# A two-layer attention and expert kernel: one pair of tiles runs ahead, and the expert loop begins with 256 tokens

**Profile.** The page is one execution under the profiler, slowest core; times in us unless marked ns, Lnnn a source line. Parts: engine busy times, 40 slices in busy tenths (PEclk is TensorE's granted clock), DMA queues, the critical chain, the costliest instruction groups (busy, mean ns, idle before and its releaser), DMA issues.

```text
span 128.4 us, 2125 instructions
## 1 busy us (share of the span) xinstructions
PE 119.5 (93%) x698; PEld 100.0 (78%) x698; DVE 84.2 (66%) x312; ACT 55.7 (43%) x113; POOL 24.1 (19%) x32
## 2 busy tenths in 40 slices
PE   6996999999999968999999999999999968899990
PEld 6385979988898867988988989889989867757530
DVE  0868899485649984766676697738457989684010
ACT  3568415856135223253431151791411704874602
POOL 1434713504150068000000030000000114030000
PEclk9999959999999999999999999999999999999999
DMA  3999120031200000000000000000000000000022
GB/s 116 325 325 352 55 87 0 5 123 27 95 0 8 0 0 0 0 3 5 0 0 0 0 0 5 0 0 3 0 0 5 0 0 0 0 0 0 0 82 82
DMA packets 3467, 5.46 MB, mean 43 GB/s; under 512 B 385, under 2 KB 1665, under 8 KB 3458
## 3 DMA queue, kind: packets, MB, share of 16 engines
q1 hardware_dynamic: 3456, 5.34, 12.6%
q10 hardware_dynamic: 2, 0.00, 0.0%
HBM read 4.82 MB, written 0.52 MB: 42 GB/s over the span
## 4 chain that ended last, share of the span: by engine, by line
PE 84%; DVE 7%; issue 3%; ACT 2%; POOL 2%; ACTq 0%; DVEq 0%; POOLq 0%
PE expert_ps L1053 19%; PE gate_ps L1018 6%; PE gate_ps L1019 6%; PE val_ps L1021 6%; PE val_ps L1018 6%; PE val_ps L1019 6%; PE gate_ps L1021 6%; PE expert_ps L1136 3%; PE side L1136 3%; PE val_ps L912 2%; PE expert_ps L912 2%; DVE ln_stats L564 2%; PE gate_ps L929 1%; PE gate_ps L917 1%; DVE x L737 1%
## 5 line engine op out<-in xcount | busy, mean ns | idle before, releaser
L448 ACT ACTIVATE silu_g<-gate_ps 128x512 f32<-128x512 f32 x32 | 19.0, 597 | 44.2 <-PE gate_ps L1021 38.5
L1053 PEld LDWEIGHTS expert_ps<-w_sb,gated 128*128 128x128 f32 x256 | 31.0, 192 | 2.6 <-DVE x L737 1.2
L1053 PE MATMUL expert_ps<-w_sb,gated 128*128 128x128 f32 x256 | 31.3, 275 | 1.0 <-DVE x L737 1.0
L726 DVE TENSOR_TENSOR gated<-val_ps,silu_g 128x512 f32<-128x512 f32 x32 | 22.1, 690 | 11.2 <-PE val_ps L1021 8.8
L310 POOL TENSOR_TENSOR ln_rstd<-ln_var,neg_half_power 128x2 f32<-128x2 f32 (+1 forms) x12 | 10.3, 854 | 77.0 <-DVE ln_var L571 76.9
L737 DVE SCALAR_TENSOR_TENSOR x<-expert_ps,route,x 128x128 f32<-128x128 f32 x56 | 15.8, 344 | 9.1 <-PE expert_ps L1053 6.6
L1018 PE MATMUL gate_ps<-xn_hi,w_lo 128*128 128x512 f32 x32 | 14.0, 438 | 1.3 <-issue 1.3
L1019 PE MATMUL val_ps<-xn_hi,w_hi 128*128 128x512 f32 x32 | 12.7, 396 | 0.0
L1019 PE MATMUL gate_ps<-xn_hi,w_hi 128*128 128x512 f32 x32 | 12.7, 396 | 0.0
L1018 PE MATMUL val_ps<-xn_hi,w_lo 128*128 128x512 f32 x32 | 12.7, 395 | 0.0
L1021 PE MATMUL val_ps<-xn_lo,w_hi 128*128 128x512 f32 x32 | 12.6, 395 | 0.0
(11 more groups left out here) (204 smaller groups left out, 170.3 us busy)
## 6 DMA issues: line engine op xcount, KB each, us to landing
w_raw<-w SPq DMA_DIRECT2D x8, 256.0 KB, 4.5
w_sb<-w SPq DMA_DIRECT2D x8, 128.0 KB, 4.4
x_in<-x SPq DMA_DIRECT2D x2, 256.0 KB, 3.2
tw_raw<-ternary_w SPq DMA_DIRECT2D x1, 512.0 KB, 6.4
small<-pack SPq DMA_DIRECT2D x1, 334.0 KB, 3.2
small<-pack SPq DMA_DIRECT2D x1, 274.5 KB, 4.8
out<-q_six SPq DMA_DIRECT2D x1, 256.0 KB, 2.0
out<-q_six SPq DMA_DIRECT2D x2, 128.0 KB, 2.0
```

The costliest lines, as they stand in the source:

```text
L448: nc.scalar.activation(silu_g[n % SG][:, :], gate_ps[n % 2][:, :], ACT.Silu).then_inc(silu_ready, 1)
L726: nc.vector.tensor_tensor(gated[n % SW][:, :], val_ps[n % 2][:, :], silu_g[n % SG][:, :], ALU.mult).then_inc(gated_ready, 1)
L1053: last = nc.tensor.matmul(expert_bank(g, t)[:, t * P:(t + 1) * P], gated[(CHUNKS_PER_EXPERT * g + c) % SW][:, t * P:(t + 1) * P], w2_sb[:, ...
```

**Starting point.**

| | before |
|---|---|
| median of 3 runs | 130.25 us (130.1 to 130.94) |
| the profiled execution | 130.16 us, span 128.4 us, mean granted clock 0.987 |
| busy: TensorE, VectorE, ScalarE, GpSimd | 93%, 66%, 43%, 19% |
| the chain that ended last | TensorE 84%, VectorE 7%, issue 3%, ScalarE 2%, GpSimd 2% |

**Task.**

```python
x = x + focused_linear_attention(layernorm(x), ctx)   # "first attention"; keys: relu(ctx@Wk+bk)+eps, / softplus(scale), cubed, renormed
x = x + moe(layernorm(x))       # 8 experts, top 2 by router logits; h = x @ W1.T; (val * silu(gate)) @ W2.T
x = x + softmax_attention(layernorm(x), ctx)          # "second attention"
x = x + ternary_ffn(layernorm(x))
# x: (2, 512, 128), ctx: (2, 77, 128), FFN width 256 per expert, 16 heads
```

**Change tried.** The loop now runs over 18 blocks: experts 0 and 1 each take the first pair of tiles, then the second pair (256 tokens each), and the other experts and the second half take 512 tokens as before. So there are 36 chunks. On every engine the first pair's work stands ahead of the second pair's. Keys take their bias from a tile on VectorE (`row_sb` now has 77 rows), not from a matmul, and their squares and sums are done on VectorE, not on ScalarE. The rest of the second half's first attention, the second pair's last transpose, the first half's router and the query-key product of the second attention move into the loop. The layer norm of the second half is applied on ScalarE. Three of six filler groups stay, with other lengths.

```diff
-WARM = [5, 1, 3, 2, 8, 0]
+WARM = [8, 1, 2]
+FIRST = 2
+BLOCKS = ([(e, t0, t0 + TILES // 2) for t0 in (0, TILES // 2) for e in range(FIRST)]
+          + [(e, 0, TILES) for e in range(FIRST, EXPERTS)] + [(e, TILES, 2 * TILES) for e in range(EXPERTS)])
...
# GpSimd
             for k in (0, 1):
                 rstd(ln0(k, 0), *PARTS0[k][1:])
+            k_root()
             w1_rest(0)
-            k_root()
-            rstd(ln0(2, 0))
-            w1_rest(1)
             for k in (0, 1):
                 q_root(k)
-            for k in (0, 1):
-                rstd(ln0(k, 1), *PARTS0[k][1:])
+            rstd(ln0(0, 1), *PARTS0[0][1:])
+            w1_rest(1)
+            rstd(ln0(2, 0))
+            rstd(ln0(1, 1), *PARTS0[1][1:])
...
# ScalarE
             for n in range(N_CHUNKS):
                 silu(n)
                 if n == 0:
+                    xn2_whole(0)
+                    normalise(x_in[1], ln0(2, 0), (0, 1))
+                if n == 1:
+                    normalise(x_in[1], ln0(2, 0), (2, 3))
+                if n == 3:
+                    xn2_rounded(1)
+                    xn1_columns(2)
+                    xn2_whole(1)
...
# VectorE, keys
+                link(nc.vector.tensor_scalar(bias_eps[:, :], row_sb[:, 0:C], FOCUS_EPS, None, ALU.add))
+                link(nc.vector.tensor_tensor(k_sum[:, :, :], kv[:, :, 0, :], bias_eps broadcast, ALU.add))
+                divided = nc.vector.scalar_tensor_tensor(out=k_div, in0=k_sum, scalar=FOCUS_EPS, in1=gate_ps[1] broadcast, op0=ALU.max, op1=ALU.mult)
+                link(nc.vector.tensor_tensor(k_pow[:, 0, :, :], k_div[:, :, :], k_div[:, :, :], ALU.mult))
+                link(nc.vector.tensor_tensor(k_cube[:, :, :], k_pow[:, 0, :, :], k_div[:, :, :], ALU.mult))
+                link(nc.vector.tensor_tensor(k_pow[:, 1, :, :], k_cube[:, :, :], k_cube[:, :, :], ALU.mult))
+                link(nc.vector.tensor_reduce(k_sums[:, :, :], k_pow[:, :, :, :], AX.X, ALU.add))
...
# VectorE, ahead of the loop
+            ln_end(x_in[0], ln0(0, 0), *PARTS0[0][1:])
             softplus_end()
+            ln_end(x_in[0], ln0(1, 0), *PARTS0[1][1:])
+            keys()
+            values()
+            q_third(0)
+            keys_end()
+            att0_begin(0)
+            q_third(1)
+            kv_mask()
             dve.wait_ge(x_loaded[1], 16)
             ln_sums(x_in[1], ln0(2, 0))
+            att0_norm(0)
+            att0_end(0)
+            ln_begin(x1[0], ln0(0, 1), *PARTS0[0][1:])
+            att0_begin(1)
             ln_var_sum(ln0(2, 0))
+            ln_end(x1[0], ln0(0, 1), *PARTS0[0][1:])
+            att0_norm(1)
+            att0_end(1)
             xn2_rest(0)
+            ln_begin(x1[0], ln0(1, 1), *PARTS0[1][1:])
+            ln_shift_out(ln0(2, 0))
...
# TensorE
             keep_warm(expert_ps[0], WARM[0])
-            bias_rows()
             ctx0_keys_values()
+            ln_T(xn1T_ps[0], ln0(0, 0), *PARTS0[0][1:])
             inverse_row()
+            q_project(0)
+            ln_T(xn1T_ps[1], ln0(1, 0), *PARTS0[1][1:])
+            q_project(1)
             ctx1_keys_values()
...
-            ln_T(expert_ps[1], ln0(2, 0))
-            pe.wait_ge(v1_ready, 1)
-            keep_warm(val_ps[1], WARM[3])
-            q_project(2)
-            ctx1_wq_keys()
-            keep_warm(val_ps[1], WARM[4])
-            sum_squares(2)
-            att0_products(2)
-            for k in (0, 1):
-                pe.wait_ge(att0_read, k + 1)
-                ln_T(xn2T_ps[k], ln0(k, 1), *PARTS0[k][1:])
-            sum_sixths(2)
-            keep_warm(val_ps[1], WARM[5])
-            router(0)
-            for n in range(B * CHUNKS):
+            keep_warm(expert_ps[1], WARM[1])
+            pe.wait_ge(att0_read, 1)
+            ln_T(xn2T_ps[0], ln0(0, 1), *PARTS0[0][1:])
+            for n in range(N_CHUNKS):
                 chunk_up(n)
+                if n == 3:
+                    pe.wait_ge(xn2T_ready, 1)
+                    ln_T(xn1T_ps[2], ln0(2, 0))
+                    pe.wait_ge(att0_read, 2)
+                    ln_T(xn2T_ps[1], ln0(1, 1), *PARTS0[1][1:])
...
+                if n == 4:
+                    router(0)
+                if n == 5:
+                    q_project(2)
+                if n == 8:
+                    sum_squares(2)
+                if n == 9:
+                    att0_products(2)
+                if n == 9:
+                    sum_sixths(2)
...
+                if n == 21:
+                    ctx1_wq_keys()
```

More of the change, by code:

```diff
@@ L42, with added_at, last_block @@
 RAW = 4
+FIRST = 2
+BLOCKS = ([(e, t0, t0 + TILES // 2) for t0 in (0, TILES // 2) for e in range(FIRST)]
+          + [(e, 0, TILES) for e in range(FIRST, EXPERTS)] + [(e, TILES, 2 * TILES) for e in range(EXPERTS)])
+N_CHUNKS = CHUNKS_PER_EXPERT * len(BLOCKS)
+SECOND = CHUNKS_PER_EXPERT * min(b for b, (_e, t0, _t1) in enumerate(BLOCKS) if t0 >= TILES)
+ADDS = [0]
+for _e, _t0, _t1 in BLOCKS:
+    ADDS.append(ADDS[-1] + _t1 - _t0)
+def added_at(b, t):
+    return ADDS[b] + t - BLOCKS[b][1] + 1
+def last_block(t, limit=len(BLOCKS)):
+    return max((b for b in range(limit) if BLOCKS[b][1] <= t < BLOCKS[b][2]), default=None)
+LN0_ORDER = [(0, 0), (1, 0), (0, 1), (2, 0), (1, 1), (2, 1)]
 LN1_ORDER = [(0, 0), (0, 1), (1, 0), (2, 0), (1, 1), (2, 1)]
@@ L140, in build @@
         ln_var = [sb(f"ln_var_{i}", [P, TILES]) for i in LN]
+        ln_shift = sb("ln_shift", [P, TILES])
         ln_rstd = [sb(f"ln_rstd_{i}", [P, TILES]) for i in LN]
         ln_out_ring = [sb(f"ln_out_{h}", [P, TILES, C]) for h in range(B)]
-        ln_out = [ln_out_ring[h] for h, _t0, _t1 in PARTS0 + PARTS0 + [PARTS[k] for k, _which in LN1_ORDER]]
+        ln_out = [ln_out_ring[h] for h, _t0, _t1 in [PARTS0[k] for k, _which in LN0_ORDER] + [PARTS[k] for k, _which in LN1_ORDER]]
         xn1T = per_half("xn1T", [P, N_TOK])
@@ L273, in part_cols, with expert_bank, bank_mates, expert_cols @@
             return slice(PARTS[k][1] * P, PARTS[k][2] * P)
-        def expert_bank(g, t):
-            return expert_ps[(g + 1) % 2 if g == B * EXPERTS - 1 and t >= TILES // 2 else g % 2]
+        def expert_bank(b):
+            return expert_ps[b // 2 % 2 if b < 2 * FIRST else b % 2]
+        def bank_mates(b):
+            return (b, b ^ 1) if b < 2 * FIRST else (b,)
+        def expert_cols(b, i):
+            at = i + (TILES // 2 if b < 2 * FIRST and b % 2 else 0)
+            return slice(at * P, (at + 1) * P)
+        def last_part0(t1):
+            return max(k for k, (h, p0, _p1) in enumerate(PARTS0) if h * TILES + p0 < t1)
+        def width(n):
+            _e, t0, t1 = BLOCKS[n // CHUNKS_PER_EXPERT]
+            return (t1 - t0) * P
         block = ctx.enter_context(nc.Block())
@@ L430, in xn2_rounded, with normalise @@
                 h, t0, t1 = PARTS0[k]
[L431 to L438, removed]
+                copy_T(xn2_hi[h][:, cols0(k)], xn2T_ps[k][:, 0:(t1 - t0) * P], ln0(k, 1), xn2_hi_ready)
+            def normalise(src, i, tiles):
+                act.wait_ge(shift_ready, 1)
+                for t in tiles:
+                    nc.scalar.activation(ln_out[i][:, t, :], src[:, t, :], ACT.Identity, bias=ln_shift[:, t:t + 1],
+                                         scale=ln_rstd[i][:, t:t + 1]).then_inc(ln_ready[i], 1)
             def route_tanh(h):
@@ L488, in _ @@
             nc.scalar.preload_act_table_set("silu_and_others")
+            xn1_columns(0)
+            q_first(0)
             w_hi(0)
-            for k in (0, 1):
[L491 to L497, removed]
+            xn1_columns(1)
+            q_square(0)
@@ L498, in _ @@
+            q_first(1)
+            q_square(1)
             w_hi(1)
-            for k in (0, 1):
-                q_sixth(k)
+            q_sixth(0)
             ctx1_reads()
[L502 to L506, removed]
-            w_hi(2)
[L508 to L512, removed]
-            for n in range(B * CHUNKS):
+            q_sixth(1)
@@ L514, in _ @@
+            w_hi(2)
+            xn2_rounded(0)
+            for n in range(N_CHUNKS):
                 silu(n)
                 if n == 0:
-                    route_tanh(0)
-                if n in (1, 3, 5, 7, 9):
-                    w_hi(3 + n // 2)
-                if n == 11:
+                    xn2_whole(0)
[7 more added lines that the diff above has]
+                if n == 4:
+                    route_tanh(0)
+                if n == 5:
+                    q_first(2)
+                if n == 6:
+                    q_square(2)
+                if n in (7, 9, 11, 13, 15):
+                    w_hi(3 + (n - 7) // 2)
+                if n == 8:
+                    q_sixth(2)
+                if n == 16:
+                    xn2_rounded(2)
+                if n == 18:
@@ L520, in _ @@
                     xn2_whole(2)
[L521 to L524, removed]
+                if n == 19:
                     abs_sums()
                 if n == 20:
+                    route_tanh(1)
```

(194 more changed lines are left out.)

190 lines of the change are left out of this document (76 added, 114 removed).

**Outcome.** The kernel now needs 6.5% more time.

| | before | after |
|---|---|---|
| median | 130.41 us | 139.11 us (138.49 to 140.84) |
| ratio to before | 1 | 1.0647, 95% interval 1.0586 to 1.0708 |
| the profiled execution, span | 128.4 us | 136.7 us (138.49 us in all) |
| mean granted clock | 0.987 | 0.938 |
| busy: TensorE, VectorE, ScalarE, GpSimd | 93%, 66%, 43%, 19% | 88%, 64%, 41%, 18% |

The change made the kernel about 8.5 us slower. The forecast was slower by 2.35 us with a range up to 135.4 us, so the way was right and the size wrong.

The account below looks back on a forecast made before the run. TensorE was taken to bound the loop, so added work costs its full length and only an earlier start pays. Sum: 130.25 - 3.6 + 5.3 + 1 = 132.9 us; predicted 132.6 us, range 129.0 to 135.4.

Parts of the forecast that it names:

- The moved work: Second half's transposes, projection, sums, products, the router and small pieces, put into the expert loop: about 5.3 us at full length.
- The start of the loop: Ahead of the expert loop: first matmul near 21.2 us, where the loop started at about 25.9 us before.
- effective start: Loop start counting the first matmul's low part, waiting on VectorE until about 22.7 us: 22 to 22.5, gaining 3.6 us.
- the first pair's reciprocal deviation: Layer norm ahead of the loop: ended at 19.82 us before, expected at about the same time, near 20.
- this order: On GpSimd, the first pair's deviation still stands behind the second pair's root; no separate time given.
- The clock: Short 256-token chunks leave TensorE gaps and fewer fillers may leave the clock low at the start: about 1 us more.
- The tail: The kernel's tail stays as it is; no time added.
- strongest way to the other side: First pair's deviation 2.5 us earlier, loop effectively near 19, kernel about 128.5 us; faster by over 1% given 0.18.

**Why the prediction had the direction right and the size wrong.**

The measured time is about 8.5 us above the kernel before (ratio 1.0647), where 2.35 us were forecast. The main cause is this: 5.2 us of work was put into a loop in which TensorE has no slack, the loop began only 1.27 us earlier (at 24.47 us, 25.74 before), and its first chunks and its middle lost further time. The moved work was forecast. What was not forecast, or priced too low, are three losses: a late start, a low clock and two waits. They come to about 7 us: with GpSimd's subtractions moved, TensorE kept busy ahead of the loop by filler matmuls, and the second half's transposes and router one chunk later, the same changed kernel took 132.09 us and not 138.89. That is close to the 132.6 us that was forecast, but for another kernel than the one the forecast was made for.

- **The moved work: right.** The forecast put 5.3 us of transposes, projection, sums, products and router into the loop at full price. The trace shows 5.2 us, and with 2.6 us of it issued twice all that followed came 2.87 us later.
- **The start of the loop: the step that failed first.** The forecast had the first matmul near 21.2 us and an effective start, with the wait for the low part of the tokens counted in, at 22 to 22.5 us: a gain of 3.6 us. The first matmul came at 24.47 us, its low part at 25.57 us. The forecast had put the first pair's reciprocal deviation at about the same time as before, near 20 us, and 1.2 us behind it for normalising, transposing and rounding; nothing in it allowed for a GpSimd instruction holding up one of VectorE. The deviation came at 21.89 us and those steps took 2.6 us. The change had put GpSimd's 1.26 us subtractions beside two steps of VectorE on this path, and each lost about 1 us: the key features took 1.48 us for 0.48, the normalisation 1.53 us for 0.60. With only these subtractions moved, both went back to 0.48 and 0.60 us, the loop began at 22.90 us, and the kernel took 137.92 us. The Trainium skill, page "SBUF — State Buffer", section "Who interferes with whom", says that VectorE and GpSimd share a pair of ports which one instruction holds to its end, and that a `tensor_scalar` can be among those that need it. The trace agrees: 1.28 us for a 0.28 us instruction, which ended only after GpSimd's had. Moving the subtractions gave back 1.57 of the 3.3 us by which the first matmul was late. The rest no run took apart. Two things in the rows bear on it. GpSimd's root for the keys took 1.20 us, 0.69 before, in every run of the changed kernel. And with the subtractions moved, the first pair's variance was ready at 19.53 us, but GpSimd did the second pair's root first (19.88 us, 0.69 us long) and the normalisation began at 21.28 us; the forecast had named this order without a price.
- **The clock: named, and priced too low.** The forecast gave 1 us for clock and gaps together. Ahead of the loop TensorE now stood still for 3.26 us and more, and its granted clock was 0.50 (1.2 GHz) from 12.8 to 29.3 us. With fillers in the idle stretches the clock was 1.00, the loop began 1.28 us earlier (each pair's products took 0.73 us and not 1.31), the first four chunks took 4.42 us and not 5.61, and the kernel took 137.40 us. Of the 4.42 us about 1.5 are waits and not work, so clock and gaps together cost 2.7 us in these chunks alone. The Trainium skill, page "TensorE: Matmul & The Clock Gate", section "What's actually happening", says that a throttled clock is the default and that activity lifts it. The trace agrees: 0.54 in these chunks without the fillers, 1.00 with them.
- **Two waits in the middle of the loop: not in the forecast at all.** It took TensorE's work there as the only limit. The second half's chain of attention and layer norm now runs inside the loop on VectorE, GpSimd and ScalarE and ended too late for the chunk behind which TensorE takes it up: 1.43 us for the normalised tiles and 1.10 us for the copied columns. The deviation itself was ready at 59.65 us, about when the first wait began; VectorE's normalisation stood in its list behind an addition and that chunk's multiplication and began at 60.74 us. With the transposes and the router one chunk later on TensorE both waits were gone, the stretch up to the query-key product was 3.3 us shorter, and the kernel took 135.87 us. The waits also cost a second time: when the loop began earlier, by GpSimd's order or by fillers, the clock fell to 0.53 to 0.62 right behind them and about 1.6 us of the gain was lost.
- **The tail: right.** From the last down matmuls to the end it is 26.60 us, 26.95 us before.

The sum for the loop, from its first matmul to its last down matmuls, is 85.63 us (24.47 to 110.10) against 75.71 us before (25.74 to 101.45): 9.9 us more. Of that, 5.2 us is moved work, 1.2 us the clock in the first four chunks, about 1.5 us their waits (4.42 us at the full clock, where 24 matmuls at 0.12 us are 2.9 us; most of it is the wait for the low part), and 3.3 us the middle of the loop; a gap of 1.30 us that the kernel before had in its loop is gone. That gives 9.9 us. The terms come from different runs, so the exact match is partly luck. Less the 1.27 us of the earlier start and 0.35 us in the tail it is 8.3 us, the difference of the two spans.

Even mended, the kernel is 1.45% slower than before, by the same balance that the forecast drew: the loop begins 3.1 us earlier (22.68 against 25.74 us) and is 5.4 us longer (81.14 us, 22.68 to 103.82, against 75.71), of which 5.2 us is moved work. The forecast's strongest way to the other side, a deviation 2.5 us earlier, did not come about: it came 2.1 us later.

**What to carry to other kernels.**

Where one engine already works without a gap, moving work into its stretch costs that work's length; count what the earlier start brings against it first. Then look at what else the new order puts side by side: a step that takes 0.48 us alone took 1.48 us here next to another engine's long instruction. And look for each place where the busy engine must take up another engine's result, because a short wait there is paid as a wait and, where the clock then falls, once more.

**What the runs showed of the hardware that was not expected.**

- A VectorE instruction on two values per partition took 1.21 us, and not 0.17, beside a GpSimd subtraction of 512 values per partition. In the three cases seen (1.21, 1.28 and 1.28 us) the instruction ended 0.03 to 0.09 us after GpSimd's: what was left of the other engine's instruction set the price. Not every VectorE instruction pays it: four of the statistics instructions of the layer norm took 0.86 us beside the same subtraction (from 14.24 us, with GpSimd's at 14.48 us) and 0.86 us without it.
- The granted clock fell to 0.57 over 4 us (68 to 72 us) with TensorE busy all that time, behind two waits of 1.43 and 1.10 us that lay 6.7 us apart. In the profiled execution of the changed kernel the same two waits brought no such fall. The runs don't show what decides it.
